# Taking TensorE's unread matrix products out of the first stage of an attention kernel

## The edit

All calls of `keep_busy` are taken out: 30 products ahead of everything, 4 ahead of the first chunk's products, 4 ahead of the first maxima, and 3 and 6 times 2 among the first steps of maxima; with them go their function, the constant tile, its memset on GpSimd and the semaphore.

```diff
-        filler = sb("filler", [P, 512], BF16)
-        filler_s = sem("filler_ready")
...
-            pool.memset(filler[:, :], 1.0).then_inc(filler_s, 1)
             link(pool.memset(neghalf[:, :], -0.5))
...
-            def keep_busy(count, bank=B_OUT):
-
-                for _ in range(count):
-                    pe.matmul(ps[:, bank, :], filler[:, 0:P], filler[:, :], start=True, stop=True)
-
-            pe.wait_ge(filler_s, 1)
-            keep_busy(30)
             pe.wait_ge(k_s, 16)
             pe.wait_ge(identb_s, 1)
...
             first_turn(0)
-            keep_busy(4)
             qkv(0, 0)
...
             first_queries()
             pe.wait_ge(v_taken, 1)
-            keep_busy(4, B_V)
...
                 if s == 0:
                     first_turn(CHUNKS - 1)
-                    keep_busy(3, B_V)
                     qkv(CHUNKS - 1, 0)
                 elif s < STEPS - 1 and s % UT == 0:
-                    keep_busy(2, B_V)
                     qkv(s // UT, 1)
                 elif s < STEPS - 1:
-                    keep_busy(2, B_V)
                     if s == 1:
                         pe.wait_ge(ht_s, CHUNKS)
                     first_keys(s // UT + 1)
```

## What the kernel has to compute

```python
x = x + _L0_attn_a_ref(_layernorm(x), qkv_w, qkv_b, proj_w, proj_b)
x = x + _L0_ffn_ref(_layernorm(x), W_r, W_k, W_v, mu_r, mu_k)
x = x + _L0_attn_b_ref(_layernorm(x), w_qkv, w_proj, b_proj)
x = x + _L0_ffn_ref(_layernorm(x), W_r, W_k, W_v, mu_r, mu_k)

# _L0_attn_a_ref, N = 2048, H = 16, D = 8
qkv = x @ qkv_w.T + qkv_b
q, k, v = ...
q, k = _apply_rope(q), _apply_rope(k)
attn = softmax(einsum('bhnd,bhmd->bhnm', q, k) * scale)
out = einsum('bhnm,bhmd->bhnd', attn, v)
return out.transpose(0, 2, 1, 3).reshape(B, N, C) @ proj_w.T + proj_b
```

## Where the time went without the edit

| what | value |
| --- | --- |
| time, median of 3 runs | 717.94 us (715.88 to 718.52) |
| the profiled execution: own time, span | 717.32 us, 715.3 us |
| mean granted TensorE clock | 0.994 |
| VectorE, ScalarE, TensorE busy over the span | 93%, 88%, 95% |
| L1388 maxima on VectorE | x512, mean 1219 ns |
| L738 exp on ScalarE | x1024, mean 596 ns |
| L849 unread products | x53, 14.5 us busy, median 379 ns of one |

### One profiled run, no edit

One profiled execution on the slowest core, in us unless ns is written; L12 is line 12 of the kernel. 1 busy time (PEld: TensorE's weight loads), 2 busy tenths in 40 slices (PEclk: granted clock), 3 DMA queues, 4 the chain that ended last, 5 costly groups with the idle time before them and its releaser, 6 DMA issues. The chain is left out here.

```text
span 715.3 us, 19113 instructions
## 1 busy us (share of the span) xinstructions
PE 676.3 (95%) x7867; PEld 268.7 (38%) x7867; DVE 664.5 (93%) x773; ACT 626.5 (88%) x1160; POOL 258.2 (36%) x635
## 2 busy tenths in 40 slices
PE   7679899999999999999999999999999999998877
PEld 4443233333333333333333333333333333355665
DVE  7799799999999999999999999999999999895476
ACT  5649799999999999999999999999999999975335
POOL 7858747677114111411143114111421141212321
PEclk9999999999999999999999999999999999999999
DMA  4001212000000000000000000000000000000002
GB/s 128 9 16 30 45 40 49 20 17 17 17 17 17 16 17 17 17 16 17 17 17 16 17 17 17 16 17 17 17 17 17 17 14 12 9 1 1 1 1 60
DMA packets 50246, 14.93 MB, mean 21 GB/s; under 512 B 45680, under 2 KB 49904, under 8 KB 50160
## 3 DMA queue, kind: packets, MB, share of 16 engines
q1 hardware_dynamic: 50160, 13.72, 8.7%
HBM read 2.29 MB, written 1.05 MB: 5 GB/s over the span
## 5 line engine op out<-in xcount | busy, mean ns | idle before, releaser
L1388 DVE TENSOR_REDUCE mpart<-ps 128x2 f32<-128x1024 f32 x512 | 581.8, 1219 | 15.4 <-PE ps L947 15.1
L738 ACT ACTIVATE probs<-ps 128x512 f32<-128x512 f32 x1024 | 554.6, 596 | 28.5 <-PE ps L1012 13.4
L962 PE MATMUL ps<-probs,vt 128*32 128x256 f32 x4096 | 325.6, 392 | 3.0 <-ACT kn_raw L727 2.1
L1012 PE MATMUL ps<-qb,kb 64*128 64x256 bf16 x2048 | 201.5, 275 | 6.9 <-DMA qb<-qn_raw 4.5
L947 PE MATMUL ps<-kb,qa 64*128 64x512 bf16 x1024 | 196.1, 380 | 5.9 <-ACT kb L654 3.4
L1012 PEld LDWEIGHTS ps<-qb,kb 64*128 64x128 bf16 x2048 | 59.7, 94 | 215.8 <-ACT probs L738 193.1
L962 PEld LDWEIGHTS ps<-probs,vt 128*32 128x32 f32 x4096 | 82.0, 108 | 147.8 <-issue 72.8
L517 POOL TENSOR_SCALAR negm<-mpart 128x8 f32<-128x8 f32 x32 | 7.9, 246 | 261.2 <-DVE mpart L1388 261.2
L947 PEld LDWEIGHTS ps<-kb,qa 64*128 64x128 bf16 x1024 | 50.2, 94 | 31.1 <-ACT kb L654 3.9
L510 POOL TENSOR_TENSOR excess<-mpart,negm 128x8 f32<-128x8 f32 x96 | 19.6, 204 | 90.1 <-DVE mpart L1388 84.9
L560 POOL TENSOR_TENSOR rsum<-first_raw,negone 128x32 f32<-128x32 f32 x7 | 38.2, 5457 | 0.0
(11 more groups left out here) (135 smaller groups left out, 393.5 us busy)
## 6 DMA issues: line engine op xcount, KB each, us to landing
x<-x_dram SPq DMA_DIRECT2D x4, 256.0 KB, 6.8
qb<-qn_raw SPq DMA_TRANSPOSE x64, 2.3
out_dram<-x SPq DMA_DIRECT2D x4, 256.0 KB, 2.4
qa<-qn_raw SPq DMA_TRANSPOSE x62, 2.4
w<-w_dram SPq DMA_DIRECT2D x1, 641.0 KB, 8.1
kb<-kn_raw SPq DMA_TRANSPOSE x32, 2.4
w<-w_dram SPq DMA_DIRECT2D x1, 384.0 KB, 6.2
kc<-k_dram SPq DMA_DIRECT2D x1, 192.0 KB, 3.1
```

The costliest lines, as they stand in the source:

```text
L738: act.activation(probs[:, j % PROBS, :], ps[:, bank(key), :], ACT.Exp, scale=SCALE).then_inc(ring_used, 1)
L962: last = pe.matmul(ps[32 * h:32 * h + 32, B_OUT, cols], vt[:, 2 * s + half, HQ * quad_of(n) + h, :], probs[:, j % PROBS, half * QW:(half + ...
L1012: last = pe.matmul(ps[:, bank(key), half * QW:(half + 1) * QW], kb[rows, 2 * quad_of(n) + h // 2, tile * P:(tile + 1) * P], qb[rows, n % 2 ...
L1388: dve.tensor_reduce(mpart[:, n % 2, t, 2 * pr:2 * pr + 2, j], ps[:, B_PAIR + 2 * pr:B_PAIR + 2 * pr + 2, :], AX.X, ALU.max).then_inc(pair_ ...
```

## Forecast, written ahead of the run

VectorE's maxima were taken to bound the kernel from about 24 us. About half of a 3 + 3 us loss of pace, less half of 2 us gained, gave +2 us, 720 us; the prediction was 719.7 us, range 715.4 to 724.5.

## Timing with the edit

Run time went up by 0.51%.

The changed kernel takes 721.26 us (median of 9 runs, 719.75 to 724.03), the kernel before beside it 718.14 us (9 runs, 715.88 to 719.70). The ratio is 1.0051, 95% interval 1.0038 to 1.0064: slower by about 3.7 us by the ratio, 3.1 us by the medians. The profiled execution took 721.03 us with a span of 719.1 us, 3.8 us more than before; its mean granted clock is 0.982 against 0.994.

A forecast was written before the change was run, and what follows sets the result against it.

The forecast's parts named there:

- a loss of pace: TensorE at 1.2 GHz at the start and partly from 20 to 46 us: about half of 3 + 3 us lost.
- The maxima bound the stage from 24 us: VectorE's maxima bound the kernel from about 24 us; a shift at 46 us should reach the end one for one.
- The 30 products at the start and the memset: Ahead of everything: their own time is worth nothing, but without them the first real work starts at 1.2 GHz.
- Slow work ahead of the first maxima: Q, K, V and turnings queued ahead of the first maxima may delay them by 0 to 3 us.
- The shorter queue: Products gone from TensorE's queue around the maxima save some 2 us if TensorE keeps its pace; half of it counted.
- The three products ahead of the last chunk's K: In TensorE's queue before the last chunk's K products: taking them out saves about 0.8 us.
- The four ahead of the first maxima: In TensorE's queue before the first maxima: taking them out saves about 0.1 us.
- The pairs ahead of the turning of keys: In the loop of maxima: each pair costs 0.46 us; three such pairs save up to 1.3 us.
- A turn of the loop: At 1.2 GHz a turn (5.4 us) takes about 0.8 us longer, for each of four turns; clock partly comes back.
- The other side: Strongest contrary case: real work alone holds 2.4 GHz from about 14 us, the queue's 2 us are all gained: 715.9 us.

The follow-up runs named there:

- the changed kernel's second run: The changed kernel, none of the 53 products, measured once more beside the kernel before: 721.47 us against 718.33, ratio 1.0044 (1.0026 to 1.0062).

## Looking back

### Why the prediction was right, and where two of its terms missed

The prediction was 719.7 us, range 715.4 to 724.5, by a loss of pace that outweighs a shorter queue. Measured are 721.26 us. The forecast shift was 1.8 us and the measured one 3.1 to 3.7, so the mechanism and the sign were right and the forecast size was about half of the measured one; a change within 0.5% had been given the greatest chance, 0.63, and the ratio of 1.0051 (1.0038 to 1.0064) lies on that edge. The main cause of the loss: without the four unread products ahead of the first maxima and the three behind them, TensorE's granted clock fell from 1.00 to 0.50 (2.4 to 1.2 GHz) at 23.0 to 24.4 us and stayed there for 6 to 7 us, in all four profiled executions without them, and the chain that feeds VectorE's maxima ran at half pace. With these seven alone taken out the kernel's time was 1.0041 times that of before (1.0025 to 1.0056), with all 53 taken out 1.0051 times (1.0038 to 1.0064), and with these seven alone kept 0.9995 times (0.9983 to 1.0007). With the seven in place the clock still fell there in two of four profiled executions, but for some 3 us. Whether the four or the three alone would do stays open.

- *The maxima bound the stage from 24 us, and a shift there reaches the end one for one.* Right for the change: the ninth step's maxima began 3.47 us later, the first products of scores 3.47 us, the span ended 3.8 us later. In the six profiled executions of the other edits and of the changed kernel's second run it holds only roughly: the span's shift differs from that of the ninth step's maxima by -0.7 to +5.3 us.
- *The 30 products at the start and the memset are worth nothing in their own time, but without them TensorE starts at 1.2 GHz.* Right in both. The first K and Q products (sixteen records) took 3.60 us against 2.04 us, yet the first maxima came only 0.17 us later, and with the 30 taken out alone the ratio is 0.9999 (0.9985 to 1.0013). The Trainium skill, page "TensorE: Matmul & The Clock Gate", section "Part 1: The HAM clock gate", says "the default state is throttled, and activity releases the throttle"; the traces agree: 264 ns from one to the next among the 30 against 217 ns among the four at 22.59 us. In the changed kernel real work alone had a granted clock of 0.50 in 17 of the 26 us behind 24 us, but 1.00 from 14 to 24 us.
- *Slow work ahead of the first maxima delays them by 0 to 3 us.* The low end: 0.17 us. By 14.3 us TensorE turned x at full pace again (0.60 us for four transposes against 1.09 at 9.12 us), and VectorE's own rotating and splitting, 13 to 22.5 us, covered the rest.
- *The shorter queue is worth 2 us.* This term was mis-sized: about 1 us. The three products ahead of the last chunk's K, put at 0.8 us, cost nothing. They ended at 26.28 us, and the K products behind them needed ScalarE's copy of the turned chunk (25.75 us, 0.58 us long), which ended at 26.33. What stands in front of a wait on another engine is free up to that wait's end. The four ahead of the first maxima, put at 0.1 us, cost 0.06: the maxima's products began 1.19 us after the turning of the queries with them and 1.13 us without. The pairs ahead of the turning of keys cost 0.34 us a turn, not 0.46: a turn took 5.03 us instead of 5.37 where the clock was full, in the changed kernel as with the loop's products moved behind the real work.
- *A turn of the loop (two steps of maxima and one turning of keys) takes 0.8 us longer at 1.2 GHz, four turns, about half of that since the clock comes back in between.* The mechanism was right, and the price of a turn nearly so: the two low turns of the loop lost 0.89 and 0.96 us. The sum was mis-sized: put at 1.5 us, it came to 3.6, since three of the four turns were low and not half of them (17 of 26 us), and the first of the three cost 1.79 us, over twice the price. Against before, VectorE's successive starts lost 1.60 us from the first to the second maxima, 0.19 to the third, won 0.34 in the next turn at full clock, then lost 0.89 and 0.96 us. The greatest term, 1.60 us, belongs to a turn that the prediction didn't cost by itself: there the turning of x (1.11 against 0.65 us), ScalarE's copy, the K products (2.08 against 1.16) and the maxima follow each other with nothing between, so all their lengthening shows.
- *The other side, the clock held by real work alone from 14 us on*, didn't happen in any profiled execution without the seven: all four of them have PEclk 0.50 within 23 to 31 us. It may have come near in unprofiled ones: of 20 executions of the changed kernel 18 had a mean granted clock of 0.982 to 0.989, and two had 0.993 (before: 0.992 to 0.996) and took 718.87 and 718.95 us, against a median of 718.33 before.

Taken together, the forecast was +1.5 us for the delay at the start, +1.5 for the low turns and -1 for the shorter queue where the clock is full. The trace has +0.17, +3.64 and -0.34, which is 3.47 us. The first and the second term missed in opposite directions, by 1.3 and 2.1 us, so part of the forecast's nearness is luck.

How the loss divides between the first low stretch and the later ones is not settled. The traces give the two about equal shares (1.8 us from the first to the third maxima, 1.9 us from the fifth step's to the ninth's), but with the seven alone kept the later low stretches were in the trace and the time was that of before, and with the seven alone taken out only the first was there and the time was that of the whole change. Single executions of every kernel here, before too (715.52 to 720.34 us), spread over 2 to 6 us, more than either share. The mean granted clocks point to both having a price: with the seven alone kept, six executions at 0.989 to 0.992 took 718.3 to 719.8 us and four at 0.993 to 0.998 took 716.8 to 717.4, under the median of before. If so, the median came out level because the shorter queue paid for the later stretches. That isn't shown, as the kernel before spreads as widely at one clock (716.1 and 719.2 us, both at 0.995).

### What to carry to other kernels

Look for the few unread products that earn their place. Here it was where the real work is sparse and on the path: seven at the first dependent chain did the work of 53, and with them and the others in place the thirty at the start did none that could be measured. Before pricing such a product, look at what the instruction behind it waits for: in front of a wait on another engine it was free (three of them), in front of ready work a pair cost 0.34 of its 0.46 us. And take the loss at the lower clock from the links that follow each other without slack, not from the average turn.

### What the runs showed that had not been expected

- The clock fell in a stretch where TensorE's longest wait was only 1.5 us: in the changed kernel waits of 1.49 and 0.73 us ended at 22.59 and 23.72 us, and the fall came at about 24.4 us, within the next wait, of 0.88 us. It was busy for 0.68 of the 2 us from 22 to 24 us, against 1.64 in the kernel before; ahead of the second fall, from 36 to 38 us, for 0.89 against 1.91. Earlier in the same execution it had waited 0.74 and 0.69 us between groups of 1.2 us, without a fall, and the kernel before had waited 1.64 us ahead of the first queries without one.
- The moment is not fixed to the program. With products of the same kind in place the clock stayed at 1.00 through this stretch in the trace of the kernel before, and fell for some 3 us at 23.0 us with the 30 taken out and at 24.2 us with the 12 of the loop moved behind the real work. In both of these executions TensorE had waited 2.4 us for the first queries, against 1.64 us before. The Trainium skill, page "TensorE: Matmul & The Clock Gate", section "Part 1: The HAM clock gate", warns of the warm-up that it is "run-variable"; the first K and Q products at the cold start took 3.60, 3.79 and 3.42 us in three executions that had no products ahead of it, which agrees.
- In the profile's rows PEclk reads 1.00 from the start of the span, also where the products pass at half pace (3.60 us for the group that takes 2.04 otherwise). In the first microseconds the durations tell the clock, not that column.
